# The front of a fused attention kernel in a new order: decays as constant rows, k's last parts in halves, a fourth score bank, filling products

**Profiler page.** One profiled execution on the slowest core, in us unless ns is written; L12 is line 12 of the kernel. 1 busy time (PEld: TensorE's weight loads), 2 busy tenths in 40 slices (PEclk: granted clock), 3 DMA queues, 4 the chain that ended last, 5 costly groups with the idle time before them and its releaser, 6 DMA issues.

```text
span 185.2 us, 4294 instructions; the slowest of 8 cores (182.3 to 185.2 us)
## 1 busy us (share of the span) xinstructions
PE 169.5 (92%) x1678; PEld 114.2 (62%) x1678; DVE 127.7 (69%) x276; ACT 118.0 (64%) x225; POOL 50.5 (27%) x97
## 2 busy tenths in 40 slices
PE   7979978799899989998999999999897998999993
PEld 7748533463554448757665777567675575767882
DVE  6799488686792202199899867899576995885042
ACT  2484811473989853545676579955996568795263
POOL 8950012010116800059005810038200265000000
PEclk9999995556999999999999999999999999999999
DMA  3785736373100000004000030000210000300000
GB/s 81 172 152 152 211 94 160 103 212 85 49 8 1 5 0 0 4 0 115 0 4 0 0 90 2 4 0 2 58 60 0 4 0 0 90 0 34 0 0 28
DMA packets 7811, 9.15 MB, mean 49 GB/s; under 512 B 1584, under 2 KB 6122, under 8 KB 7786
## 3 DMA queue, kind: packets, MB, share of 16 engines
q1 hardware_dynamic: 7792, 8.89, 18.7%
HBM read 4.99 MB, written 0.26 MB: 28 GB/s over the span
## 4 chain that ended last, share of the span: by engine, by line
PE 57%; DVE 17%; ACT 15%; DMA 4%; issue 4%; POOL 1%; SPq 1%; ACTq 0%
PE ps L1042 8%; PE ps L1317 7%; PE ps L1059 5%; PE ps L1185 4%; PE ps L1251 4%; PE ps L1273 4%; DVE negm L922 4%; PE ps L1297 3%; PE ps L1116 3%; PE ps L1165 2%; PE ps L1072 2%; DMA angle_in<-in_angle 2%; PE ps L1361 2%; DMA qS<-mT 2%; PE ps L1303 2%
## 5 line engine op out<-in xcount | busy, mean ns | idle before, releaser
L621 POOL TENSOR_TENSOR pT<-pT 128x512 f32<-128x512 f32 x16 | 20.3, 1273 | 62.8 <-DVE pT L1007 58.1
L922 DVE TENSOR_REDUCE negm<-ps 128x1 f32<-128x384 f32 (+3 forms) x56 | 24.3, 493 | 8.4 <-PE ps L1122 8.3
L717 ACT ACTIVATE pT<-ps 128x512 f32<-128x512 f32 x40 | 21.8, 593 | 11.6 <-PE ps L1171 11.3
L1042 PE MATMUL ps<-mats,pT 128*128 128x128 f32 x160 | 25.2, 281 | 0.3 <-DVE pT L959 0.2
L1059 PEld LDWEIGHTS ps<-mean_w 128*128 128x128 f32 x170 | 23.0, 208 | 3.7 <-issue 2.5
L1059 PE MATMUL ps<-mean_w 128*128 128x128 f32 x170 | 23.7, 293 | 1.0 <-POOL mean_w L548 1.0
L1042 PEld LDWEIGHTS ps<-mats,pT 128*128 128x128 f32 x160 | 17.6, 141 | 9.3 <-ACT pT L811 2.6
L1317 PE MATMUL ps<-wqkv,hT 128*128 128x512 f32 x32 | 17.1, 620 | 1.5 <-ACT hT L753 1.0
L784 ACT ACTIVATE pT<-ps 128x512 f32<-128x512 f32 x16 | 9.6, 598 | 7.0 <-PE ps L1317 6.9
L995 DVE TENSOR_REDUCE ss<-pT 128x8 f32<-128x512 f32 x16 | 10.9, 679 | 3.8 <-ACT pT L784 3.8
L1251 PEld LDWEIGHTS ps<-v_cross,pT 128*64 128x64 f32 x128 | 8.6, 137 | 7.3 <-ACT pT L816 4.7
(11 more groups left out here) (161 smaller groups left out, 341.8 us busy)
## 6 DMA issues: line engine op xcount, KB each, us to landing
v_cross<-v_own SPq DMA_DIRECT2D x6, 260.0 KB, 3.3
wqkv<-in_wqkv SPq DMA_DIRECT2D x2, 512.0 KB
qP<-part SPq DMA_DIRECT2D x6, 128.0 KB
kP<-part SPq DMA_DIRECT2D x6, 128.0 KB
w<-in_w SPq DMA_DIRECT2D x2, 341.0 KB
wqkv<-in_wqkv SPq DMA_DIRECT2D x2, 256.0 KB
wo<-in_wo SPq DMA_DIRECT2D x2, 256.0 KB
rope<-in_rope SPq DMA_DIRECT2D x1, 512.0 KB, 4.8
```

The lines of the kernel that those rows point to most:

```text
L621: pool.tensor_tensor(r[:, u, :], t1[:, u % 2, :], t2[:, u % 2, :], ALU.add).then_inc(f_rope, 1)
L717: act.activation(dst, src, ACT.Exp).then_inc(a_exp, 1)
L922: dve.tensor_reduce(negm[:, t, par, pair:pair + 1], bank[:, off:off + P * (t + 1)], AX.X, ALU.max, negate=True).then_inc(a_max, 1)
L1042: last = pe.transpose(bank[:, P * t:P * t + P], src(t), ident)
```

**Starting point.**

| | before |
|---|---|
| median of the runs | 187.12 us |
| profiled execution: its own time, span of the slowest core | 186.8 us, 185.2 us (core 7) |
| spans of the eight cores | 182.3 to 185.2 us |
| mean granted TensorE clock of the cores | 0.951 to 0.972 |
| busy share of the span: PE, DVE, ACT, POOL | 92%, 69%, 64%, 27% |
| first scores (L1116) start | 22.81 us |
| first transposed scores (L1165) start | 33.07 us |

**Computes.**

```python
q_rot = _rotate(q, cos, sin)
k_rot = _rotate(k, cos, sin)
scores = jnp.einsum('bhqd,bhkd->bhqk', q_rot, k_rot) / jnp.float32(math.sqrt(dh))
xi = jnp.exp(log_xi)
i = jnp.arange(n, dtype=jnp.float32)
d_mat = jnp.abs(i[:, None] - i[None, :])
decay_bias = -(d_mat[None, :, :] / xi[:, None, None]) * e_g[:, None, None]
scores = scores + decay_bias[None]
causal = jnp.tril(jnp.ones((n, n), dtype=bool))
scores = jnp.where(causal[None, None], scores, jnp.float32(-jnp.inf))
attn = jax.nn.softmax(scores, axis=-1)
out = jnp.einsum('bhqk,bhkd->bhqd', attn, v)
...
x = x + _L0_attn_ref(_layernorm(x, axis=-1), ...)
x = x + _L0_ffn_ref(_layernorm(x, axis=-1), ...)
```

**Change tried.**

- The decay of a score is now a constant row (the coefficient, in three bf16 parts) times a row of centred positions (position minus 256, exact in bf16). GpSimd makes the coefficients in nine small steps, ScalarE spreads them along the row in one copy; VectorE keeps one reciprocal, and waits for one of GpSimd's steps before it.
- The normalised input comes earlier on VectorE, ahead of the last three steps of the angles; sine is taken before cosine, and the products follow that order.
- The remainders and the lowest part of k, and k's operand of the first pair, are made in halves of 256 columns; one of the halves is copied by VectorE.
- The first 28 score banks go round four banks instead of three, and the last six transposed ones round six; the list of steps is new.
- TensorE multiplies fillers (`keep_warm`) between the picks and after the first nine score units; 16 fillers ahead of the picks become 2.
- The loads of later weights change places in the DMA queue, and the copy of the second stage's masks (`band`) moves behind the placing copies. Eight DMAs of decay rows take the place of six.
- A way to add the maxima by a product instead of a DMA is there, but its list of pieces (`DIRECT_PIECES`) is empty.

```diff
+PICK_BANKS = {(0, 0): (0,), (0, 1): (4,), (1, 0): (2, 5), (1, 1): (3,)}
...
-S_BANKS, ST_BANK0, ST_BANKS, PV_BANK, MISC_BANK = 3, 3, 3, 6, 7
+DIRECT_PIECES = ()
+PV_BANK, MISC_BANK = 6, 7
+S_WIDE, ST_NARROW = 28, 34
+S_WARM = (2, 2, 2, 2, 2, 2, 1, 1, 1)
+
+
+def s_bank(slot):
+
+    return (0, 1, 2, PV_BANK)[slot % 4] if slot < S_WIDE else (slot - S_WIDE) % 3
+
+
+def st_bank(slot):
+
+    return 3 + slot % 3 if slot < ST_NARROW else (slot - ST_NARROW) % 6
...
+    "turn_max": (657, 987, 1638, 2329, 2951, 3287),
...
             sp.wait_ge(a_filled, 2)
+            sp.wait_ge(dec_filled, 2)
             for par in range(2):
-                sp.dma_start(qP[extra_rows(par, EXTRA_K, 0), :, :],
-                             kP[extra_rows(par, EXTRA_Q, 0), :, :]).then_inc(a_packed, 16)
+                sp.dma_start(qP[extra_rows(par, EXTRA_Q, 0), :, :], centred[:]).then_inc(a_packed, 16)
+                sp.dma_start(kP[extra_rows(par, EXTRA_K, 0), :, :], centred[:]).then_inc(a_packed, 16)
+            sp.wait_ge(dec_filled, 4)
+            for side, dst, slot in ((0, kP, EXTRA_Q), (1, qP, EXTRA_K)):
+                for par in range(2):
+                    top = 3 * PAIRS * (2 * side + par)
+                    sp.dma_start(dst[extra_rows(par, slot, 0), :, :],
+                                 dec_rows[top:top + 3 * PAIRS, :]).then_inc(a_packed, 16)
             pack(sp, 0, 0)
             pack(sp, 0, 1)
             pack(sp, 1, 0)
             pack(sp, 0, 2)
             pack(sp, 1, 1)
-            sp.wait_ge(dec_steps, 5)
-            for side, dst, slot in ((0, qP, EXTRA_Q), (1, kP, EXTRA_K)):
-                for par in range(2):
-                    top = 3 * PAIRS * (2 * side + par)
-                    sp.dma_start(dst[extra_rows(par, slot, 0), :, :],
-                                 dec_part[top:top + 3 * PAIRS, 2, :]).then_inc(a_packed, 16)
             pack(sp, 1, 2)
...
-            sp.dma_start(rope[:], d["rope"]).then_inc(rope_in, 16)
-            sp.dma_start(qkscale[:], d["qkscale"]).then_inc(rope_in, 16)
+            load_mlp(0)
...
-                if i == 0:
-                    load_mlp(0)
                 if i == 1:
                     load_attention(1)
                 if i == 2:
+                    sp.dma_start(rope[:], d["rope"]).then_inc(rope_in, 16)
+                    sp.dma_start(qkscale[:], d["qkscale"]).then_inc(rope_in, 16)
+                if i == 3:
...
+            pool.memset(dec_rows[POS_ROW:ONES_ROW + 1, :], 1.0).then_inc(dec_filled, 1)
+            pool.wait_ge(pos_made, 1)
+            pool.tensor_scalar(centred[:], pos[0:3 * PAIRS], -float(HALF), None, ALU.add).then_inc(dec_filled, 1)
+            pool.wait_ge(dec_filled, 2)
...
+            def decay_coefficients():
+
+                pool.wait_ge(gate_exp, 2)
+                pool.tensor_scalar(dec[:, 2:3], dec[:, 1:2], 1.0, None, ALU.add).then_inc(dec_steps, 1)
+                pool.tensor_tensor(dec[:, 9:10], dec[:, 0:1], dec_in[:, 2:3], ALU.mult).then_inc(dec_steps, 1)
+                pool.wait_ge(gate_steps, 3)
+                pool.wait_ge(dec_steps, 2)
+                pool.tensor_tensor(dec[:, 4:5], dec[:, 9:10], dec[:, 3:4], ALU.mult).then_inc(dec_steps, 1)
+                for m in range(2):
+                    src, prod_m, left = dec[:, 4 + 2 * m:5 + 2 * m], dec[:, 5 + 2 * m:6 + 2 * m], dec[:, 6 + 2 * m:7 + 2 * m]
+                    pool.wait_ge(dec_steps, 3 + 3 * m)
+                    pool.tensor_copy(dec_b[:, m:m + 1], src).then_inc(dec_steps, 1)
+                    pool.wait_ge(dec_steps, 4 + 3 * m)
+                    pool.tensor_tensor(prod_m, dec_b[:, m:m + 1], dec_in[:, 3 + m:4 + m], ALU.mult).then_inc(dec_steps, 1)
+                    pool.wait_ge(dec_steps, 5 + 3 * m)
+                    pool.tensor_tensor(left, src, prod_m, ALU.add).then_inc(dec_steps, 1)
...
+                if side == 0 and p3 == 2:
+                    decay_coefficients()
...
+            pool.memset(negm_w[:], 0.0).then_inc(wide_zero, 1)
+            pool.memset(ones_b[:], 1.0).then_inc(wide_zero, 1)
+            pool.wait_ge(wide_zero, 2)
...
+            ln_rsqrt(LN_ATT)
             act.wait_ge(dec_loaded, 16)
             act.activation(dec[:, 0:2], dec_in[:, 0:2], ACT.Exp, scale=-1.0).then_inc(gate_exp, 1)
-            ln_rsqrt(LN_ATT)
-
+
+            act.wait_ge(angle_steps, 6)
+            act.activation(a_sin[:], theta[:, 3, :], ACT.Sin, scale=angle_in[:, 1:2]).then_inc(angle_sin, 1)
             act.wait_ge(angle_steps, 7)
             act.activation(a_cos[:], theta[:, 4, :], ACT.Sin, scale=-1.0, bias=angle_in[:, 2:3]).then_inc(angle_sin, 1)
-            act.activation(a_sin[:], theta[:, 3, :], ACT.Sin, scale=angle_in[:, 1:2]).then_inc(angle_sin, 1)
             act.wait_ge(ident_in, 16)
             act.copy(ident_b[:], ident).then_inc(masks_b, 1)
+            act.wait_ge(dec_steps, 9)
+            act.copy(dec_rows[0:DEC_ROWS, :], dec[:, 8:9].broadcast_to([DEC_ROWS, TOK])).then_inc(dec_filled, 1)
...
+            act.wait_ge(fills, 5)
+            act.wait_ge(a_proj, 5)
+            act.copy(vA[:, :, :, 0:AD], ps[:, 6, :].rearrange("p (t h d) -> p t h d", t=NT, h=AH)).then_inc(a_v, 1)
+            for half in range(2):
+                cols = slice(HALF * half, HALF * half + HALF)
+                act.wait_ge(a_rest, 2 + half)
+                act.copy(part[:, 1, 1, cols], rest[:, 1, cols]).then_inc(a_mid, 1)
+
+            act.wait_ge(a_picked, 1)
+            act.copy(operand(0, 0), ps[:, PICK_BANKS[0, 0][0], :]).then_inc(a_placed, 1)
+            act.wait_ge(a_picked, 3)
+            act.copy(operand(1, 0)[:, 0:HALF], ps[:, PICK_BANKS[1, 0][0], 0:HALF]).then_inc(a_placed, 1)
+            act.copy(operand(0, 1), ps[:, PICK_BANKS[0, 1][0], :]).then_inc(a_placed, 1)
+            act.wait_ge(a_picked, 5)
+            act.copy(operand(1, 1), ps[:, PICK_BANKS[1, 1][0], :]).then_inc(a_placed, 1)
...
+            ln_scale(LN_ATT, xn)
+            dve.wait_ge(dec_steps, 1)
+            dve.reciprocal(dec[:, 3:4], dec[:, 2:3]).then_inc(gate_steps, 1)
...
+                for n, (u, table) in enumerate(((2 * side + 1, a_sin), (2 * side, a_cos))):
...
             a_products(0)
             a_rotated(0)
             a_products(1)
-            a_remainder(0)
+            a_remainder(0, whole)
             a_rotated(1)
-            dve.wait_ge(dec_steps, 2)
-            dve.scalar_tensor_tensor(dec_c[:, 1], dec_part[0:DEC_ROWS, 0], dec_in[:, 3:4], dec_c[:, 0],
-                                     ALU.mult, ALU.add).then_inc(dec_steps, 1)
-            a_lowest(0)
-            a_remainder(1)
-            dve.wait_ge(dec_steps, 4)
-            dve.scalar_tensor_tensor(dec_part[0:DEC_ROWS, 2], dec_part[0:DEC_ROWS, 1], dec_in[:, 4:5], dec_c[:, 1],
-                                     ALU.mult, ALU.add).then_inc(dec_steps, 1)
-            a_lowest(1)
+            a_lowest(0, whole, 1)
+            a_remainder(1, first_half)
+            a_remainder(1, second_half)
+            a_lowest(1, first_half, 2)
+            a_lowest(1, second_half, 3)
+            dve.wait_ge(a_picked, 4)
+            dve.tensor_copy(operand(1, 0)[:, HALF:TOK], ps[:, PICK_BANKS[1, 0][1], HALF:TOK]).then_inc(a_placed_k, 1)
...
-            for u in range(4):
+            for u in (1, 0, 3, 2):
...
-            keep_warm(16)
+            keep_warm(2)
...
+            pick_part(0, 0, 0)
+            pe.wait_ge(dec_filled, 4)
+            pick_decay(0, 0)
+            pe.wait_ge(a_prod, 4)
+            pick_part(0, 1, 0)
+            pick_decay(0, 1)
+            keep_warm(2)
+            for pair in range(PICKED):
+                pick_part(0, pair, 1)
+            keep_warm(1)
+            for pair in range(PICKED):
+                for half in range(len(PICK_BANKS[1, pair])):
+                    pick_part(1, pair, 0, half, n=2)
+                    pick_decay(1, pair, half)
+            for pair in range(PICKED):
+                pick_part(0, pair, 2).then_inc(a_picked, 1)
+            keep_warm(2)
+            for half in range(2):
+                pick_part(1, 0, 1, half, n=2 + half)
+                pick_part(1, 0, 2, half, n=2 + half).then_inc(a_picked, 1)
+            pick_part(1, 1, 1, n=3)
+            pick_part(1, 1, 2, n=3).then_inc(a_picked, 1)
...
-                        if k == 0 and slots[par] >= S_BANKS:
-                            pe.wait_ge(a_max, S_MAXIMA[slots[par] - S_BANKS])
+                        before = slot_before(s_bank, slots[par])
+                        if k == 0 and before is not None:
+                            pe.wait_ge(a_max, S_MAXIMA[before])
...
+                if u < len(S_WARM):
+                    turned = sum(ATT["turn_max"][i] < ATT["scores"][u] for i in range(len(MAX_PIECES)))
+                    if turned:
+                        pe.wait_ge(a_maxT_sb, turned)
+                    keep_warm(S_WARM[u])
```

(157 more changed lines are left out.)

67 lines of the change are left out of this document (28 added, 39 removed).

**Predicted.** The prediction saw no full engine between 9 and 67 us, but a chain of VectorE's parts of k, its maxima and ScalarE's exponentials. Sum: 187.1 - 2.5 (front) - 3.5 (attention) = 181.1 us, so 181 us; range 176.5 to 185.8 us.

**Outcome.** New time over old: 0.9886, so faster.

The time went from about 187.1 us (the median before) to 184.85 us; the ratio is 0.9886, with a 95% interval of 0.9846 to 0.9926. So the kernel became faster by 1.1%, about 2.1 us by the ratio and 2.3 us between the medians, where 6 us were forecast. The ratio and the median before leave out executions in which the cores of one die ran at a lower clock, as they did in 11 of the 14 of the kernel before.

A forecast was written before the change was run, and what follows sets the result against it.

The forecast's parts named there:

- What bounds the kernel: Between 9 and 67 us: no engine full; VectorE's parts of k, its 60 row maxima and ScalarE's 40 exponentials follow one another.
- The front: End of the front, up to the first scores: these were to come some 2.5 us earlier than 22.81 us.
- The wait without a price: Front: VectorE waits for one sum on GpSimd before its reciprocal, so the angles are ready later; no size given.
- The decay work: Front: two steps of 0.74 us leave VectorE's chain of parts of k, taking off 1.5 us.
- What had been put at nothing: Front: the earlier normalised input on VectorE was to gain nothing more, as the angles wait for GpSimd's sum.
- The halves: Front, from k's last part to the first scores: halving k's last steps wins about 1.1 us of 2.0 us.
- The rival that the forecast named: GpSimd's sum 2 us late, angles slip, clock halves all the same, fillers delay transposed scores: about 189 us; chance slower 0.06.
- The attention: First attention: 3.5 us of VectorE's 8.4 us idle ahead of its maxima won back; exponentials start and end earlier by as much.
- The fourth bank and the fillers: Attention: a fourth score bank lets scores run ahead, fillers hold the clock up for most of the stretch; together 3.5 us.

**Why the prediction was wrong.**

**The main cause.** The change won 3.5 us in the attention, as forecast, and lost 1.5 us of it in the front, where a gain of 2.5 us had been forecast: the first scores start at 24.27 us instead of 22.81 us. The larger part of this miss is GpSimd's longer list of work, ahead of a sum that VectorE waits for. With the two rows of centred positions made by VectorE instead of GpSimd, and the fill that they need moved ahead, the kernel took 182.67 us instead of 184.85 us, and the first scores came at 21.61 us. That is 2.66 us of the 4.0 us between the forecast start and the measured one; the other 1.3 us stayed away there too.

**What bounds the kernel: right in the main.** The forecast saw a chain of VectorE's parts, then its maxima, then ScalarE's exponentials. Moving the front by 2.66 us in that run moved the time by 2.2 us. But one path had no price in it, the queue that issues the DMAs. With only the awaited sum given back to VectorE, a core at full clock had its first scores 0.9 us earlier than the changed kernel's core at full clock (22.16 against 23.07 us), and its last copy of the attention's outputs no earlier (63.49 against 63.41 us). That kernel took 184.38 us, with an interval that overlaps the changed kernel's, so the awaited sum alone isn't the cause; the length of GpSimd's list is.

**The front: wrong, and this is the step that failed.** The forecast counted 1.5 us of decay work taken off VectorE's chain of parts and 1.1 us won by making k's last steps in halves, some 2.5 us together. It noted that VectorE would wait for a sum on GpSimd, but put no price on it, and it put the earlier normalised input at nothing. The kernel before, at the lines that the terms are measured from (the last is its first maxima):

```profile
10.98 0.72 ACT L659 ACTIVATE a_cos<-pT,angle_in 128x512 f32<-128x512 f32 x1
...
12.94 0.68 DVE L881 SCALAR_TENSOR_TENSOR pT<-ps,a_cos 128x512 f32<-128x512 f32 x1
...
14.48 0.69 DVE L886 TENSOR_TENSOR pT<-pT 128x512 f32<-128x512 f32 x1
...
23.17 0.76 DVE L922 TENSOR_REDUCE negm<-ps 128x1 f32<-128x256 f32 x2 [2.36 <-PE ps L1122]
```

The terms on the slowest cores, in us; each column adds up to its last row:

| | before | changed | changed, rows of positions on VectorE | change forecast |
|---|---|---|---|---|
| start of the first function of the angles (cosine before, sine after) | 10.98 | 13.59 | 12.04 | later, no price |
| from there to the first product with it | 1.96 | 0.75 | 0.75 | 0 |
| from there to the end of k's last part | 7.87 | 7.65 | 7.67 | -1.5 |
| from there to the first scores | 2.00 | 2.28 | 1.15 | -1.1 |
| first scores | 22.81 | 24.27 | 21.61 | about -2.5 |

- The wait without a price: the angles came 2.61 us later. Two steps for the rows took 2.04 and 1.54 us on GpSimd, so the sum came at 12.10 us, and VectorE stood idle 2.27 us.
- The decay work: forecast 1.5 us, measured 0.2. The two steps of 0.74 us are gone from the chain, but others in it became longer: the sum of the two rotated products took 1.32 us instead of 0.69, the halves 0.76 us a pair instead of 0.68 and 0.69 us whole, and VectorE waited 0.21 us for a copy of ScalarE's.
- What had been put at nothing: 1.2 us were won between the angles and the first product. VectorE's five small decay steps that stood there before are gone, and the normalised input comes earlier; no run tells the two apart.
- The halves: forecast 1.1 us, measured 0.85 with the clock up. In the changed kernel a lower clock took it back: 2.28 us, 1.13 more than with the rows on VectorE. The granted clock was 0.78 and 0.80 of full speed in the two stretches from 16 to 24 us, so partly at the lower level of 1.2 GHz, 0.5 of full speed, after TensorE had had nothing to do for 2.68 us ahead of the first pick. That gap stood on all eight cores (2.0 to 3.0 us). One kept a clock of 1.00 and had its first scores at 23.07 us; the other seven had theirs at 24.1 to 24.5 us. With the rows on VectorE the gap was 0.3 to 0.6 us, and all eight kept their clock.

So, with the clock up, the stretch from the angles to the first scores became 2.26 us shorter, near the forecast's 2.5 us, but by luck: the decay term was far too large, and a term put at nothing made up for it. The rival that the forecast named, GpSimd's sum 2 us late, came true in its first half; what it added, that the clock would halve in the attention all the same, didn't.

**The attention: right in size and, by the runs, in its two causes.** Forecast 3.5 us less, measured 45.1 - 41.6 = 3.5 us less on the slowest cores, and 42.6 - 40.2 = 2.4 us on the best. The exact agreement is luck: 3.5 us was chosen as somewhat under half of VectorE's 8.4 us of idle time, of which 2.36 us lay ahead of the first maxima and so in the front. The fourth bank and the fillers were given as the two causes, and both out at once they leave nothing of the gain (186.9 us, ratio to the kernel before 1.0012), with VectorE's idle time ahead of its maxima at 5.8 us instead of 3.0. But they don't add up, as the forecast's words suggest: without the fillers alone the kernel took 185.18 us, with three banks alone 184.73 us, against 184.85 us with both, and the intervals of the three overlap. Without the fillers the clock fell to about 0.58 from 28 to 36 us on the slowest core, and the attention took about 42.0 us on six cores; with three banks and the fillers it took 40.6 to 40.9 us on all, and with both 40.2 us on most. So the fillers do most of the work on a core, and the fourth bank adds some 0.4 us; little of that reaches the time of the slowest core.

**What the fourth bank takes back.** It is the bank of the values, so the first product with the values waits for the last maxima in it. Two cores of the changed kernel, the slowest first:

```profile
41.94 1.82 PE L1290 MATMUL ps<-pT,vA 128*32 128x512 f32 x8 [0.78 <-DVE negm L985]
...
45.08 1.09 ACT L794 ACTIVATE pT<-ps 128x512 f32<-128x512 f32 x2 [4.33 <-PE ps L1274]
```

```profile
42.17 1.06 PE L1290 MATMUL ps<-pT,vA 128*32 128x512 f32 x8 [0.78 <-DVE negm L985]
...
43.98 1.08 ACT L794 ACTIVATE pT<-ps 128x512 f32<-128x512 f32 x2 [3.01 <-PE ps L1274]
```

TensorE waits 0.78 us on both, as on the other six. On the slowest core the clock then fell, to 0.77 at 40 to 44 us; ScalarE stood idle 4.33 us there instead of 3.01, and the attention took 41.6 us. The seven whose clock stayed up there took 40.2 to 40.3 us. With three banks the wait is gone and no core dipped there. The time is that of the slowest of eight cores, so a dip on one of them is enough to hide a gain on the others. The wait alone doesn't decide it, since seven cores had it and kept their clock; that it gives the dip its occasion fits both runs, but the wait alone wasn't taken away.

**Why GpSimd's part was missed.** The two new GpSimd steps looked small, 24 and 1 rows, and the forecast priced neither them nor what GpSimd's work does to VectorE beside it. The Trainium skill, "GPSIMD Engine Reference", section "1. Specifications", says that GpSimd's way to SBUF is shared with VectorE, with contention where VectorE's instruction has two inputs in SBUF. This case's traces agree: the sum of the two rotated products, 128x512 with both inputs in SBUF, took 1.32 us on VectorE while GpSimd was casting its 0/1 matrices, and 0.69 us before the change, when it wasn't.

**What to carry over.**

Work moved off a full engine has to be priced on the engine that takes it, at its place in that engine's list: on GpSimd a step of one row took 1.54 us here, and a sum of 128 rows 1.27 us. One wait for its result, put into another engine's chain, delays all that follows. Check a forecast term by term: a total of 2.3 us against 2.5 hid one term of 0.2 us instead of 1.5 and one of 1.2 us instead of nothing. Read a gain off the slowest core and look at the clock of each: two remedies for the same dip don't add up, and a short gap on one core in another place can take back what they win. When a stretch comes earlier, look next at what it feeds; here, the DMA queue still had earlier entries to issue when the first maxima were ready.

**What the runs showed of the hardware.**

- A step of one input on GpSimd took 1.49 to 2.04 us for 24x512 and 1.49 to 1.55 us for 1x512 elements, over the cores of the changed kernel and of the run with the sum on VectorE, while a fill of 2x512 took 0.52 us: the number of rows hardly counted, and the arithmetic cost about three times the fill. VectorE worked beside these steps, so their time alone isn't on record.
- VectorE slowed beside GpSimd: a 128x512 sum of two inputs in SBUF took 1.26 to 1.34 us while GpSimd cast its 0/1 matrices, and 0.68 to 0.71 us otherwise. The row of 24x512 took 1.66 us on VectorE while GpSimd filled a tile for 1.38 us; no run has the time of that row alone.
- The cores of one execution don't share their dips: in the changed kernel one had a clock of 1.00 from end to end, six had one dip, and one had two.
